# Two tiles of adjacency built ahead of the first layer's units, and the clearing of the surplus sums moved

### Which function is being tuned?

```python
# N = 6250 nodes of 256 values, E = 200000 edges sorted by dst; dst = 6250 * uniform**2
def _gcn_conv(x, W, b, src, dst, norm, num_nodes):
    h = x @ W
    msg = h[src] * norm[:, None]          # norm = dinv[src] * dinv[dst], with self loops
    agg = jax.ops.segment_sum(msg, dst, num_segments=num_nodes)
    return agg + b
...
    h = jax.nn.relu(_gcn_conv(x, W1, b1, src, dst, norm, num_nodes))
    h = jax.nn.relu(_gcn_conv(h, W2, b2, src, dst, norm, num_nodes))
    return _gcn_conv(h, W3, b3, src, dst, norm, num_nodes)
...
    x = x + gnn(layernorm(x))
    x = x + ffn(layernorm(x))             # routed: only the top half of the nodes pass the MLP
```

### Which lines change?

The units of tile n-2 now run within the scan of tile n (`LEAD = 2`), so none run before the scan of the third tile, and the schedule's easing from tile 24 on is gone. `LOW_END` spreads `low_first` and `high_first` over one tile per pair, past the end of the first tile's scan. The self loop of tile 1, added before by a matmul and late on GpSimd, is added like all others. The clearing of `extra` moves: that of layer 0 from ScalarE's queue to SyncE's, that of layers 0 and 1 ahead of the degrees, that of layer 2 ahead of the stores of the first layer's rows (before, layers 1 and 2 came behind those stores). The one-hot tables of the sparse degrees get a layout of four steps interleaved, and the bases of the hot tiles are computed with one instruction per chunk.

```diff
--- before.py
+++ after.py
@@ -195,23 +195,15 @@
 SPARSE_STEP = {q: sum(steps_gathered(Q[p]) for p in SPARSE_Q if p < q) for q in SPARSE_Q}
 TILE_PAIR = [FIRST[TILE_WINDOW[n]] // 2 for n in range(TD)] + [NPAIR]
 SKEW = 3
-EASE = 24
-
-
-def units_until(n):
-    x = n if n <= EASE or not TWICE else EASE + (n - EASE) * (DENSE[0] - 1 - EASE) / (DENSE[0] - EASE)
-    x = min(x, DENSE[0] - 1 + (0.3 if n > DENSE[0] else 0))
-    t = int(x)
-    whole = END[DENSE_Q[t - 1]] if t else 0
-    return whole + int((x - t) * (END[DENSE_Q[t]] - whole))
+LEAD = 2
 
 
 def due_units():
     due = []
-    ends = [units_until(n) for n in range(TD)]
+    ends = [END[DENSE_Q[n - LEAD]] if n >= LEAD else 0 for n in range(TD)]
     for j in range(NPAIR):
         total = 0
-        for n in range(1, TD):
+        for n in range(LEAD, TD):
             a, b = TILE_PAIR[n] + SKEW, TILE_PAIR[n + 1] + SKEW
             done = min(max(j + 1 - a, 0), b - a) / (b - a)
             total += int(done * (ends[n] - ends[n - 1]))
@@ -220,7 +212,7 @@
 
 
 DUE = due_units()
-SCAN = TILE_PAIR[1]
+SCAN = TILE_PAIR[LEAD]
 AHEAD_OF_STEPS, BEFORE = 2, 4
 PRODUCT_AT = [t - BEFORE if t < BEFORE else 1 + 2 * (t - BEFORE) for t in range(TILES)]
 STATS_BEFORE = 20
@@ -239,15 +231,13 @@
 DINV_AT = DEGREES_AT + 4
 assert BATCH_AT[-1] < SPILL_FIRST_AT < DEGREES_AT
 LOW_AT = DINV_AT + 3
+LOW_END = LOW_AT + TILES
 SETTLED_OF = [max(b + 1 for b, cs in enumerate(BATCHES) if cs[0] < CHD and cs[0] <= min(2 * j + 1, DSTEPS - 1) // P) if j < SCAN else 0
               for j in range(NPAIR)]
 MEASURE_AT = PROD_AT[TILES - 1] + 1
 FETCHED = [(l, n) for l in (1, 2) for n in range(DENSE[l])]
 FETCH_AT = [DUE[-1] if m == 0 or m < 4 and TD - 4 + m >= DENSE[0] else END[DENSE_Q[TD - 4 + m]] if m < 4 else END[DENSE_Q[DENSE[0] + m - 4]]
             for m in range(len(FETCHED))]
-
-
-PE_LOOPS = 1
 
 
 def by_unit(table):
@@ -293,14 +283,14 @@
 EXTRA_INS = by_unit(EXTRA_IN_AT)
 FETCHES = by_unit(FETCH_AT)
 ROWS_OUT = by_unit([u + 8 for u in PROD_AT[:2 * TILES]])
-LOOPS_AT = [START[DENSE_Q[n]] if n < DENSE[0] else DUE[TILE_PAIR[n + 1] - 1] for n in range(TD)]
-STORES = by_unit([END[PE_LOOPS] + 4 if n == PE_LOOPS else DUE[TILE_PAIR[n + 1] - 1] for n in range(TD)])
+LOOPS_AT = [START[DENSE_Q[max(n - 1, 0)]] + 45 if n < DENSE[0] else DUE[TILE_PAIR[n + 1] - 1] + 44 for n in range(TD)]
+STORES = by_unit([DUE[TILE_PAIR[n + 1] - 1] for n in range(TD)])
 
 THRESHOLDS = len(BASE_RUNS) + 3
 EPSILON = THRESHOLDS + 1
 FIRSTS = EPSILON + len(STEP_RUNS) + 1
 CONSTANTS = FIRSTS + 2
-LATER_CONSTANTS = 5
+LATER_CONSTANTS = 6
 ALL_CONSTANTS = CONSTANTS + LATER_CONSTANTS + 8
 
 
@@ -357,9 +347,10 @@
     at = (W + 1) * SBASE // 2
     DEG0 = SFIRST[TWICE]
     DEGS = SSTEPS - DEG0
-    high16 = area_a[:, at:at + DEGS * 8].bitcast(F16).rearrange("p (s n) -> p s n", n=16)
-    low8 = area_a[:, at + DEGS * 8:at + DEGS * 12].bitcast(F16).rearrange("p (s n) -> p s n", n=8)
-    at += DEGS * 12
+    DEG4 = -(-DEGS // 4)
+    high16 = area_a[:, at:at + DEG4 * 32].bitcast(F16).rearrange("p (g n i) -> p g n i", n=16, i=4)
+    low8 = area_a[:, at + DEG4 * 32:at + DEG4 * 48].bitcast(F16).rearrange("p (g n i) -> p g n i", n=8, i=4)
+    at += DEG4 * 48
     tile_hot = area_a[:, at:at + len(TILE_SPANS) * (P + 4) // 2].bitcast(F16).rearrange("p (i n) -> p i n", n=P + 4)
 
     pick = area_r[:, 0:PICK_SIZE]
@@ -367,9 +358,8 @@
 
     found_rows = area_g[:, 0:WCOLS * P].rearrange("p (k e) -> p k e", k=WCOLS)
     at = 11 * D
-    whole_i, high_i = (area_g[:, at + i * DEGS:at + i * DEGS + DEGS].bitcast(I32) for i in range(2))
-    high_s, low_s = (area_g[:, at + (2 + i) * DEGS:at + (2 + i) * DEGS + (DEGS + 1) // 2].bitcast(F16)[:, 0:DEGS]
-                     for i in range(2))
+    whole_i, high_i = (area_g[:, at + i * 4 * DEG4:at + (i + 1) * 4 * DEG4].bitcast(I32) for i in range(2))
+    high_s, low_s = (area_g[:, at + (8 + 2 * i) * DEG4:at + (10 + 2 * i) * DEG4].bitcast(F16) for i in range(2))
     slots = [area_g[:, i * D:i * D + D].bitcast(F16) for i in range(GR)]
     def more_area(l):
         return area_g if l < 1 else area_t[:, TILES * P // 2:]
@@ -448,7 +438,7 @@
     step_f = sb("step_f", [P, CH])
     counts = sb("counts", [P, CHD, W + 1])
     masks = sb("masks", [P, 2, CHD])
-    tile_base = sb("tile_base", [P, len(TILE_SPANS)])
+    tile_base, tile_at = sb("tile_base", [P, len(TILE_SPANS)]), sb("tile_at", [P, TD])
     counts16 = sb("counts16", [P, CHD, W], F16)
     part_f = sb("part_f", [P, 1])
     sel, sel_n = area_g[0:16, 6 * D:10 * D].rearrange("p (l n) -> p l n", l=8), area_g[0:16, 10 * D + P:11 * D]
@@ -468,7 +458,6 @@
     (batch_t, settled, counted_s, degs_s, degs_copied, deg_clear, deg_back, deg_s, rooted) = (sem(n) for n in (
         "batch_turned", "settled", "steps_counted", "degrees_of_sparse", "degrees_copied", "degrees_cleared",
         "degrees_back", "degrees_ready", "rooted"))
-    looped_late = sem("loops_added_late")
     (hot, used, evac, looped, stored_0, stored_s) = (sem(n) for n in (
         "hot", "used", "evac", "loops_added", "zeros_stored_first", "zeros_stored"))
     (moment, l_mm, l_h, hi_1, lo_1) = (sem(n) for n in ("moment", "l_product", "l_h", "high_first", "low_first"))
@@ -631,26 +620,30 @@
 
             def digits():
                 dve.wait_ge(settled, len(BATCHES))
-                done(dve.tensor_copy(whole_i, key_s[:, DEG0:SSTEPS]))
+                digits_of = key_s[:, DEG0:DEG0 + 4 * DEG4]
+                done(dve.tensor_copy(whole_i, digits_of))
                 done(dve.tensor_scalar(high_i, whole_i, 3, None, ALU.arith_shift_right))
                 done(dve.tensor_copy(high_s, high_i))
-                done(dve.scalar_tensor_tensor(low_s, high_i, -8.0, key_s[:, DEG0:SSTEPS], ALU.mult, ALU.add))
-                noted(dve.tensor_tensor(high16, iota16[:, 0:16].unsqueeze(1).broadcast_to([P, DEGS, 16]),
-                                        high_s.unsqueeze(2).broadcast_to([P, DEGS, 16]), ALU.is_equal))
-                noted(dve.tensor_tensor(low8, iota16[:, 0:8].unsqueeze(1).broadcast_to([P, DEGS, 8]),
-                                        low_s.unsqueeze(2).broadcast_to([P, DEGS, 8]), ALU.is_equal), "digits")
+                done(dve.scalar_tensor_tensor(low_s, high_i, -8.0, digits_of, ALU.mult, ALU.add))
+                for one_hot, n, digit in ((high16, 16, high_s), (low8, 8, low_s)):
+                    noted(dve.tensor_tensor(one_hot, iota_many[:, 0:n].unsqueeze(1).broadcast_to([P, DEG4, n, 4]),
+                                            digit.rearrange("p (g i) -> p g i", i=4).unsqueeze(2).broadcast_to([P, DEG4, n, 4]),
+                                            ALU.is_equal), "digits")
 
             def from_row(r):
                 noted(dve.tensor_scalar(ge[:, r, :], key, float(r * TILES), None, ALU.is_ge), f"from {r}")
 
             def hot_tiles(first, last_one):
-                for i in range(first, last_one):
-                    c, t = TILE_SPANS[i]
-                    noted(dve.tensor_scalar(tile_base[:, i:i + 1], step_base[:, c, 0:1], float(W - 1 - P * t), None, ALU.add))
-                dve.wait_ge(c_dve, steps["all"])
                 for i in range(first, last_one):
                     noted(dve.tensor_scalar(tile_hot[:, i], iota16[:, 0:P + 4], tile_base[:, i:i + 1], None, ALU.is_equal),
                           f"hot tile {i}")
+
+            def tile_bases():
+                for c in range(CHD):
+                    mine = [i for i, (e, t) in enumerate(TILE_SPANS) if e == c]
+                    a, b, t = mine[0], mine[-1] + 1, TILE_SPANS[mine[0]][1]
+                    noted(dve.tensor_scalar(tile_base[:, a:b], tile_at[:, t:t + b - a], step_base[:, c, 0:1], None, ALU.add),
+                          "bases")
 
             def step_masks():
                 for r in range(2):
@@ -836,6 +829,7 @@
                 if j == STEPS_AT:
                     place_steps(1)
                     step_masks()
+                    tile_bases()
                 if j in BATCH_AT and j:
                     unpack(BATCH_AT.index(j))
                 if j == NEXT_AT:
@@ -867,7 +861,7 @@
                     factors(0)
                     factors(1)
                 if j >= LOW_AT:
-                    n = -(-TILES // (SCAN - LOW_AT))
+                    n = -(-TILES // (LOW_END - LOW_AT))
                     for t in range((j - LOW_AT) * n, min((j - LOW_AT + 1) * n, TILES)):
                         low_first(t)
                 dve.wait_ge(settled, SETTLED_OF[j])
@@ -925,10 +919,8 @@
                     pe.wait_ge(summed, BANK_BEFORE[q] + 1)
                 if IS_DENSE[q]:
                     if i == 0:
-                        if l == 0 and t == PE_LOOPS:
-                            pe.wait_ge(evac, PER_TILE * (t + 1))
-                        elif l == 0:
-                            pe.wait_ge(looped, t + (t < PE_LOOPS))
+                        if l == 0:
+                            pe.wait_ge(looped, t + 1)
```

(40 more changed lines are left out.)

### What does the profiler show before the change?

The page is one execution under the profiler, slowest core; times in us unless marked ns, Lnnn a source line. Parts: engine busy times, 40 slices in busy tenths (PEclk is TensorE's granted clock), DMA queues, the critical chain, the costliest instruction groups (busy, mean ns, idle before and its releaser), DMA issues. The chain is left out here.

```text
span 2432.8 us, 28656 instructions
## 1 busy us (share of the span) xinstructions
PE 1970.8 (81%) x10097; PEld 1095.7 (45%) x10097; DVE 1029.4 (42%) x3205; ACT 526.9 (22%) x1126; POOL 1131.9 (47%) x1217
## 2 busy tenths in 40 slices
PE   6676698888867788898788887788989978855998
PEld 5563355555434445444344343343434333323566
DVE  6679586666544445422111111110534343453222
ACT  5623233333333334301111111110000000000210
POOL 4303636456554455224666555532566656513011
PEclk9856798989888889999899888899999989876999
DMA  6338434435443444655555555543767767654000
GB/s 229 87 104 273 154 123 137 129 125 175 160 136 125 142 151 166 232 184 165 185 194 204 166 174 182 172 160 135 256 242 257 254 226 237 208 183 124 11 18 25
DMA packets 166994, 402.11 MB, mean 165 GB/s; under 512 B 28651, under 2 KB 118945, under 8 KB 154056
## 3 DMA queue, kind: packets, MB, share of 16 engines
q1 hardware_dynamic: 109976, 255.74, 29.7%
q0 software_dynamic: 50592, 138.13, 18.5%
q10 hardware_dynamic: 6288, 6.42, 0.8%
HBM read 284.18 MB, written 116.01 MB: 164 GB/s over the span
## 5 line engine op out<-in xcount | busy, mean ns | idle before, releaser
L1436 POOL DMA_INDIRECT space_rows<-row_dram,src_s x947 | 936.5, 989 | 565.9 <-PE ag L958 238.0
L946 PE MATMUL ag<-space_a,space_ring 128*128 128x512 f16 x2107 | 655.5, 395 | 13.3 <-POOL space_ring L1444 8.8
L914 PE MATMUL pw<-space_tables 128*128 128x147 f16 (+1 forms) x2022 | 342.6, 254 | 129.2 <-ACT space_ring L1190 58.2
L914 PEld LDWEIGHTS pw<-space_tables 128*128 128x128 f16 x2022 | 221.5, 118 | 338.6 <-ACT space_ring L1190 73.5
L958 PE MATMUL ag<-space_rows,hots 128*128 128x512 f16 x947 | 368.4, 389 | 5.3 <-issue 4.0
L1190 ACT ACTIVATE space_ring<-pw 128x784 f16<-128x784 f32 (+1 forms) x257 | 219.3, 858 | 393.8 <-PE pw L914 299.6
L714 DVE TENSOR_TENSOR space_tables<-iota_two,space_tables 128x294 f16<-128x294 f16 (+1 forms) x1011 | 301.7, 330 | 0.0
L711 DVE TENSOR_TENSOR space_tables<-iota_many,space_tables 128x512 f16<-128x512 f16 x506 | 212.7, 420 | 142.3 <-PE pw L914 108.6
L946 PEld LDWEIGHTS ag<-space_a,space_ring 128*128 128x128 f16 x2107 | 205.3, 100 | 121.8 <-issue 20.8
L946 PE MATMUL pw<-space_b,space_ring 128*128 128x512 f16 x784 | 216.7, 399 | 7.6 <-DVE space_work L738 7.6
L946 PE MATMUL pw<-space_a,space_ring 128*128 128x512 f16 x686 | 180.4, 394 | 7.7 <-issue 7.5
(11 more groups left out here) (350 smaller groups left out, 1913.9 us busy)
## 6 DMA issues: line engine op xcount, KB each, us to landing
space_ring<-adj SPq DMA_DIRECT2D x49, 1568.0 KB
adj<-space_ring SPq DMA_DIRECT2D x34, 1568.0 KB
space_tables<-adj SPq DMA_DIRECT2D x17, 1568.0 KB
space_work<-extra SPq DMA_DIRECT2D x147, 128.0 KB
space_rows<-row_dram,src_s POOLq DMA_INDIRECT x947
extra<-hots SPq DMA_DIRECT2D x2, 6272.0 KB, 31.6
space_b<-in_x_turned SPq DMA_DIRECT2D x7, 896.0 KB, 12.6
space_a<-in_x SPq DMA_DIRECT2D x7, 896.0 KB, 5.1
```

The source lines that it names most:

```text
L914: pe.matmul(pw[v % 2][:, half, at_c:at_c + n], olo[:, j % RING // 2, :, j % 2 * 2 + i], ohi[:, j % RING, 0:n, i], start=s == FIRST[w], sto ...
L946: mm = pe.matmul(bank(q), a[:, k, :], hh[l][:, k, :], start=i == 0 and not own, stop=i == TILES - 1)
L1436: pool.indirect_dma_start(slots[g % GR], None, row_dram[STEP_LAYER[g]], bass.IndirectOffsetOnAxis(src_s[:, s:s + 1], 0)).then_inc(g_in[g % ...
```

### What were the times without the change?

| what | value |
|---|---|
| median of 3 runs | 2427.73 us (2406.94 to 2443.21) |
| the profiled execution: its time, its span | 2434.57 us, 2432.8 us |
| TensorE matmul busy, mean granted clock | 1970.8 us (81%), 0.895 |
| VectorE busy | 1029.4 us (42%) |
| ScalarE busy | 526.9 us (22%) |
| GpSimd busy | 1131.9 us (47%) |
| DMA moved | 402.11 MB, mean 165 GB/s |

### What was predicted before the run?

VectorE's one-hot tables were taken to pace the early scan, TensorE to be tighter after the stall. The terms -17.7 - 4 - 5 + 20.7 + 7 gave about +1 us; with perhaps 5 us less, 2422 us, range 2395 to 2448.

### What happened to the run time?

Faster: a run takes 1.2% less time than it did.

The changed kernel takes 2406.91 us (median of 19 runs, 2380.17 to 2424.39); the kernel before, timed beside it, 2438.95 us (19 runs, 2406.94 to 2451.32). The ratio is 0.9878, 95% interval 0.9847 to 0.991: 1.2% faster, about 30 us. The profiled execution spans 2417.9 us, 14.9 us less than that of before. It is one of the slower executions of the changed kernel (2419.68 us against the median of 2406.91 us), so the traces show about half of the gain.

The account below looks back on a forecast made before the run.

Parts of the forecast that it names:

- the 6 us that TensorE waited for them: TensorE's waits for the self loops: some of them removed, at most 6 us.
- steadier evacuation: Evacuation with a whole tile of lead: may give a few us back.
- The removed stall of 17.7 us: TensorE's wait for GpSimd's first surplus sum after 244 us: nearly all of 17.7 us removed, a few us may stay.
- its small operations crawl while VectorE is busy: GpSimd preparing its rows beside the third tile's scan: slow small operations may leave a few us of the stall.
- The 20.7 us of the first tile's units: The first tile's 49 units no longer hide under VectorE's pace: at 0.42 us each, 20.7 us added on TensorE.
- VectorE's prologue, 5 us taken off: VectorE before the scan: about 5 us removed, by digit tables taking about half and tile bases needing fewer instructions.
- The scan's end, 5 to 10 us added for the next layer's start: Fewer units cover the fetch of the next layer's first tile, where 5.2 and 7.6 us were waited: 5 to 10 more.
- The way to the other side: Evacuation waits for a slot's units or store, about 1.6 us on each of 32 tiles: 2478 us; slower by over 2% 0.06.
- the sum (+1 us): All terms for the whole kernel: -17.7 - 4 - 5 + 20.7 + 7, about +1 us.

### Why was the prediction right in its time, and wrong in its reasons?

The time forecast, 2422 us (2395 to 2448), holds the measured 2406.91 us, and a change within 2% was given 0.87. But it foresaw 5 us at most of gain where 30 us were measured, and the main cause is not in it. That the time lies in the range is luck: one term was wrong by about 44 us to one side, and a missing one of 56.6 us lies on the other.

**The main cause, missed.** The change also moves GpSimd's self-loop additions (it adds the identity to each dense tile once ScalarE has evacuated it from PSUM) to a later place in its order, relative to the evacuation they need, and so GpSimd waits much less for the evacuation with its gathers held back. Its waits of that kind fall from 187.0 to 69.5 us between 340 and 1000 us, seven runs of 13 to 16 gathers at a steady pace become none, and the time in which ScalarE stands still for a signal that the profile can't name about halves (145.6 to 77.7 us). The kernel before with the loops alone placed later took 2400.71 us against 2431.57 us (ratio 0.9868), as much of a gain as the whole change (0.9878); the changed kernel with the loops alone placed early again took 2468.09 us (1.0169). With the order as it was but a pause after each fourth gather the kernel took 0.9854 of the time of before, which speaks for the unbroken run of gathers as what does the harm; that run also cut GpSimd's waits for the evacuation to 47.3 us, so it doesn't prove it alone. The prediction took the self loops to be worth at most the 6 us that TensorE waited for them (6.3 us from 60 to 300 us), and did not price their new place in GpSimd's order. The step that failed is that reading: the cost didn't stand in the wait for the loops but in TensorE's waits for ScalarE's evacuation (52.7 us from 340 to 1000 us) and for VectorE's low halves (32.5 us), for which the sum has no term. A "steadier evacuation" was named, for "a few us", and put down to the lead; the lead without the later loops loses 1.7%. With them it (or the dropped easing of the schedule, which no run parts from it) does add something in the middle of the scan (TensorE's dense units 200 to 1500 take 608.4 us with both, 627.0 us with the later loops alone, 659.6 us before), but about as much is lost at the start.

**The removed stall of 17.7 us: wrong.** In the kernel before TensorE stood still for 17.7 us until GpSimd had the first surplus sum (of the edges beyond a window's quota). It was said that nearly all of it would go, since the sum comes a tile later and the clearings of its array are out of its way. It is 21.0 us, and a second of 22.9 us follows. With the clearings alone put back the two are 20.1 and 20.8 us, so in the changed kernel they cost nothing there. The kernel before wasn't run without them; in its trace one fetch of the sum was waited for 6.16 us beside them, against 1.74 us after, while a GpSimd addition of 128x1 held the sum for 20.40 us beside a busy VectorE. The DMA engines, which the prediction called full, were at a share of 0.59 in the stall itself. After the change the sum waits behind a self-loop addition that takes 24.02 us while VectorE is busy without a gap, and the program puts that addition, and later 16 gathers, ahead of what TensorE needs. The warning was in the prediction ("its small operations crawl while VectorE is busy") and was priced at a few us.

**The 20.7 us of the first tile's units: right.** The 49 units no longer run beside the second tile's scan and were added in full. Their last one starts at 262.8 us instead of 244.4, 18.4 us later.

**VectorE's prologue, 5 us taken off: about half.** The two digit tables take 2.6 and 1.4 us (before 4.9 and 2.5), and the last matmul of the second tile's scan starts 2.6 us earlier (240.0 against 242.6 us).

**The scan's end, 5 to 10 us added for the next layer's start: right.** The two waits there are 10.8 and 10.2 us, where they were 5.2 and 7.6: 8.2 us more.

**The way to the other side** (an evacuation that waits once per tile for a slot, 1.6 us on each of 32 tiles): the mechanism is there, but the kernel is not slower for it. From tile 5 on the first evacuation starts 0.4 to 6.3 us after the last unit of the tile that held its slot, where for tiles 4 to 27 it was over 19 us before the change. What it costs alone wasn't measured.

So the sum (+1 us) was built of a wrong -17.7 that should have been about +26 (21.0 and 22.9 against 17.7), 44 us off, and of a missing term: between the third tile and the end of the first layer 56.6 us are made up.

### What carries over to other kernels?

An engine that issues gathers and also does a step of another chain should meet that step when its input is ready. If it comes early, it costs nothing by itself in the waits of the busiest engine, but the work that it holds back comes out in one run, and here seven of eight runs of 12 to 16 gathers ended with an evacuation that started 6 to 12 us late. If an engine's idle time is put down to a signal that the profile can't name, look at what GpSimd issues in that moment; a pause between gathers is a cheap test, if it is also read what else it moves. And a wait that a change is to remove should be followed to the instruction that GpSimd is in, not to the transfer that happens to be under way.

### What did the runs show of the hardware?

- GpSimd issues indirect gathers of 128 rows one each 1.25 us, now and then with one of 2 to 4 us between. Within runs of 13 to 16, ScalarE stood still for up to 11.3 us with its input ready (until 764.4 us, after 15 gathers from 743.2 us) and VectorE for up to 10.3 us (until 889.5 us, after 14 gathers from 869.6 us); the seven latest evacuations started from 1.2 us before to 2.8 us after the end of a run. With at most four gathers in a row ScalarE has no such wait between 340 and 1000 us. What in a run holds the signals back (the descriptors, the landings, the signals' own path) no run here tells.
- A GpSimd addition of 128x128 fp16 took 0.43 us at 205.66 us, with VectorE busy 0.19 us from 205.0 to 206.2 us, and 24.02 us from 241.16 us, beside a VectorE without gaps. One of 128x1 fp32 took 20.40 us in the kernel before, where VectorE was busy 26.71 of 29 us, and 0.19 us in the kernel after, where it stood still.
- Part of the gain is TensorE's clock: over about the same work (dense units 200 to 1500) the granted clock was at its lower level, 1.2 GHz, for 116.1 us before and 54.6 us after, 71.7 us with the later loops alone, and 116.1 us in the changed kernel with the loops back early. It doesn't follow from idle time alone: with pauses between the gathers it was 88.7 us at 104.8 us idle, before 116.1 us at 112.9 us.
